# Early logit chunks taken in pairs, and late logits kept with turned signs

**Profile.** How to read it: one execution, slowest core, us unless ns; L and a number is a source line. 1 busy time by engine, 2 the same in 40 slices (tenths; PEclk the granted TensorE clock), 3 DMA queues, 4 the chain that set the end, 5 groups by cost and what they waited for, 6 DMA issues and landing times.

```text
span 394.3 us, 5808 instructions; the slowest of 8 cores (393.2 to 394.3 us)
## 1 busy us (share of the span) xinstructions
PE 379.1 (96%) x1737; PEld 271.3 (69%) x1737; DVE 277.8 (70%) x1062; ACT 244.5 (62%) x691; POOL 60.9 (15%) x82
## 2 busy tenths in 40 slices
PE   8999999999999999999999999999999999999960
PEld 6988887786886887686886887686886894333320
DVE  3388887787688698787689698787689887222242
ACT  2287788577676678577686678668585664022231
POOL 4058221231122112122000000000000000331000
PEclk9999999999999999999999999999999999999995
DMA  7994965555638665466637953426623899999919
GB/s 182 321 332 129 302 220 213 159 179 198 214 123 290 229 214 207 156 192 248 226 114 255 285 214 108 138 89 214 227 96 121 254 277 339 328 330 329 352 41 324
DMA packets 18128, 86.45 MB, mean 219 GB/s; under 512 B 4752, under 2 KB 5680, under 8 KB 9008
## 3 DMA queue, kind: packets, MB, share of 16 engines
q1 hardware_dynamic: 15504, 81.19, 61.5%
q0 software_dynamic: 1584, 3.23, 2.8%
q10 hardware_dynamic: 1008, 1.66, 1.3%
HBM read 81.26 MB, written 4.81 MB: 218 GB/s over the span
## 4 chain that ended last, share of the span: by engine, by line
PE 95%; DMA 1%; ACT 1%; DVE 0%; ACTq 0%; issue 0%
PE k_ps L881 68%; PE logit_ps L940 22%; PE k_ps L905 2%; PE score_ps L923 1%; DMA ue_raw<-ue_l 1%; ACT logits L640 1%; PE score_ps L951 0%; PE logit_ps L951 0%; ACT logits L631 0%; ACTq L644 0%; PE logit_ps L960 0%; DVE logits L832 0%; PE score_ps L993 0%; ACT chunk_factor L635 0%; DVE chunk_scale L851 0%
## 5 line engine op out<-in xcount | busy, mean ns | idle before, releaser
L564 ACT ACTIVATE k_ps<-k_ps,q_t 128x200 f32<-128x200 f32 (+20 forms) x348 | 101.2, 352 | 31.4 <-PE k_ps L881 31.2
L701 DVE SCALAR_TENSOR_TENSOR weighted<-k_ps,cat_ve,weighted 128x512 f32<-128x512 f32 (+3 forms) x78 | 56.7, 727 | 52.8 <-ACT weighted L574 37.8
L940 PE MATMUL logit_ps<-items,cat_ve 128*64 128x512 f32 (+1 forms) x416 | 86.5, 569 | 0.0
L717 DVE CUSTOM_DVE_ANT_0 x<-x,attn 128x200 f32<-128x200 f32 (+16 forms) x336 | 81.3, 304 | 0.0
L881 PE MATMUL k_ps<-x_hi_other,ue_hi 128*128 128x512 f32 (+2 forms) x196 | 75.8, 387 | 0.0
L881 PE MATMUL k_ps<-x_hi_now,ue_hi 128*128 128x512 f32 x192 | 75.7, 394 | 0.0
L881 PE MATMUL k_ps<-x_lo_other,ue_hi 128*128 128x512 f32 (+2 forms) x196 | 75.4, 385 | 0.0
L881 PE MATMUL k_ps<-x_hi_other,ue_lo 128*128 128x512 f32 (+2 forms) x196 | 75.4, 385 | 0.0
L881 PE MATMUL k_ps<-x_hi_now,ue_lo 128*128 128x512 f32 x192 | 74.8, 390 | 0.0
L881 PE MATMUL k_ps<-x_lo_now,ue_hi 128*128 128x512 f32 x192 | 74.8, 390 | 0.0
L940 PEld LDWEIGHTS logit_ps<-items,cat_ve 128*64 128x64 f32 x416 | 28.2, 137 | 52.8 <-issue 52.3
(11 more groups left out here) (122 smaller groups left out, 379.5 us busy)
## 6 DMA issues: line engine op xcount, KB each, us to landing
items<-items_l SPq DMA_DIRECT2D x48, 1024.0 KB, 12.1
x<-x_l SPq DMA_DIRECT2D x22, 1024.0 KB, 7.0
probs_out<-logits SPq DMA_DIRECT2D x7, 256.0 KB, 4.7
mask_bias<-logits POOLq DMA_DIRECT2D x1, 1562.5 KB, 11.1
mask_now<-mask_bias POOLq DMA_DIRECT2D x12, 128.0 KB, 5.5
we_raw<-we_l SPq DMA_DIRECT2D x4, 256.0 KB, 9.6
x<-x_second_l SPq DMA_DIRECT2D x2, 512.0 KB, 11.1
items<-items_end SPq DMA_DIRECT2D x4, 212.0 KB, 17.5
```

Of the source, the lines that this page charges most:

```text
L564: made = nc.scalar.activation(th[:, m, cols], th[:, m, cols], ACT.Tanh, bias=q_t[:, m, row:row + 1])
L701: nc.vector.scalar_tensor_tensor(w, th[:, m, cols], ve[:, m:m + 1], w, ALU.mult, ALU.add).then_inc(weighted_made, 1)
L717: made = nc.vector.tensor_tensor_reduce(xs, xs, attn_of(t)[:, cols], 1.0, 0.0, ALU.mult, ALU.add, pooled)
L940: made = nc.tensor.matmul(logit_ps[side * B:(side + 1) * B, bank, 0:w], cat[:, half * KT + k], items[slot][:, k, side, 0:w], start=(opens ...
```

**Old kernel.**

| | before |
|---|---|
| median time of 3 runs | 396.62 us (396.6 to 417.48) |
| the profiled execution's own time | 396.16 us |
| its span on the slowest core | 394.3 us (393.2 to 394.3 over the cores) |
| PE busy | 379.1 us (96%) |
| VectorE (DVE) busy | 277.8 us (70%) |
| ScalarE (ACT) busy | 244.5 us (62%) |
| chain that ended last | PE 95%, of it keys (L881) 68%, logit products (L940) 22% |
| HBM traffic | 218 GB/s over the span |

**Computes.**

```python
q = last_memory @ We.T                                  # 512 x 512
k = jnp.einsum('bsh,ih->bsi', all_memory, Ue)           # 512 x 200 x 512
score = jnp.einsum('bsh,h->bs', jnp.tanh(q[:, None, :] + k), Ve[0])
attn = jax.nn.softmax(score, axis=1)
ctx = jnp.einsum('bs,bsh->bh', attn, all_memory)
cat = jnp.concatenate([ctx, last_memory], axis=1)
logits = cat @ item_matrix_transpose                    # 1024 x 12500
logits = logits.at[rows, mask].set(-1000000000.0)
return jax.nn.softmax(logits, axis=1)
```

**Change tried.** The blocks behind which the 11 early chunks stand were 2, 4, 6, 8, 11, 13, 15, 18, 20, 22 and 25. They are now 4, 4, 8, 8, 13, 13, 17, 17, 20, 22 and 25. A late chunk is now written as minus the logit, minus the products, with a running minimum, so that VectorE's accumulator gives `chunk_neg_max` itself, and the instruction that turned its sign is gone. The exponential turns the sign back. `chunk_scale` is now made by ScalarE for its own pieces, and VectorE multiplies its pieces by two factors in one instruction.

```diff
-    step_of = [2 + (n * (STEPS - 3)) // (EARLY - 1) for n in range(EARLY)]
-    early_after = {t: n for n, t in enumerate(step_of)}
+    step_of = [4, 4, 8, 8, 13, 13, 17, 17, 20, 22, STEPS - 1]
+    early_after = {t: [n for n in range(EARLY) if step_of[n] == t] for t in step_of}
...
             for n, c in enumerate(late):
-                act.wait_ge(chunk_max_made, n + 1)
+                act.wait_ge(logits_out, EARLY + n + 1)
                 p = logits[:, cols_of(c)]
-                nc.scalar.activation(p, p, ACT.Exp, bias=chunk_neg_max[:, c:c + 1],
+                nc.scalar.activation(p, p, ACT.Exp, scale=-1.0, bias=chunk_neg_max[:, c:c + 1],
                                      accum_out=chunk_sum[:, c:c + 1]).then_inc(exp_made, 1)
...
-            act.wait_ge(scale_made, 1)
+            act.wait_ge(rec_made, 1)
+            nc.scalar.activation(chunk_scale[:], chunk_factor[:], ACT.Copy, scale=row_rec[:]).then_inc(act_scale_made, 1)
+            act.wait_ge(act_scale_made, 1)
...
                 if t - 1 in early_after:
-                    take_early(early_after[t - 1])
+                    for n in early_after[t - 1]:
+                        take_early(n)
...
-                nc.vector.tensor_tensor_reduce(l, l, logit_ps[:, bank, 0:widths[c]], 1.0, LEAST, ALU.add, ALU.max,
-                                               chunk_max[:, c:c + 1]).then_inc(logits_out, 1)
-                dve.wait_ge(logits_out, EARLY + n + 1)
-                nc.vector.tensor_scalar(chunk_neg_max[:, c:c + 1], chunk_max[:, c:c + 1], -1.0, None,
-                                        ALU.mult).then_inc(chunk_max_made, 1)
-
-
-            nc.vector.tensor_reduce(lane_neg_max[:], chunk_max[:], AX_X, ALU.max, negate=True).then_inc(lane_max_made, 1)
+
+                nc.vector.tensor_tensor_reduce(l, l, logit_ps[:, bank, 0:widths[c]], -1.0, LEAST_NEG, ALU.add, ALU.min,
+                                               chunk_neg_max[:, c:c + 1]).then_inc(logits_out, 1)
+
+            dve.wait_ge(logits_out, EARLY + CHUNKS)
+            nc.vector.tensor_reduce(lane_neg_max[:], chunk_neg_max[:], AX_X, ALU.min).then_inc(lane_max_made, 1)
...
-            nc.vector.tensor_scalar(chunk_scale[:], chunk_factor[:], row_rec[:], None, ALU.mult).then_inc(scale_made, 1)
-            dve.wait_ge(scale_made, 1)
...
-                    made = nc.vector.tensor_scalar(logits[:, cols], logits[:, cols], chunk_scale[:, c:c + 1], None,
-                                                   ALU.mult)
+                    made = nc.vector.tensor_scalar(logits[:, cols], logits[:, cols], chunk_factor[:, c:c + 1],
+                                                   row_rec[:], ALU.mult, ALU.mult)
...
                 if t in early_after:
-                    if early_after[t] == 0:
-
-                        pe.wait_ge(q_copied, 2)
-                    products(early_after[t])
+                    for n in early_after[t]:
+                        if n == 0:
+
+                            pe.wait_ge(q_copied, 2)
+                        products(n)
```

More of the change, by code:

```diff
@@ L81, in attention_rank @@
     FIRST_LATE = CHUNKS
-    step_of = [2 + (n * (STEPS - 3)) // (EARLY - 1) for n in range(EARLY)]
-    early_after = {t: n for n, t in enumerate(step_of)}
-    assert len(early_after) == EARLY and max(early_after) < STEPS
+    step_of = [4, 4, 8, 8, 13, 13, 17, 17, 20, 22, STEPS - 1]
+    early_after = {t: [n for n in range(EARLY) if step_of[n] == t] for t in step_of}
+    assert len(step_of) == EARLY
     slot_of = [n % RING for n in range(EARLY + RING - 1)]
@@ L165, in attention_rank @@
         both_sides = sb("both_sides", [P, P], F32)
-        chunk_max = sb("chunk_max", [P, CHUNKS], F32)
         chunk_neg_max = sb("chunk_neg_max", [P, CHUNKS], F32)
@@ L254, in attention_rank @@
         logits_out = sem("logits_out")
-        chunk_max_made = sem("chunk_max_made")
         exp_made = sem("exp_made")
@@ L263, in attention_rank @@
         rec_made = sem("rec_made")
-        scale_made = sem("scale_made")
+        act_scale_made = sem("act_scale_made")
         scaled_dve = sem("scaled_dve")
```

**Predicted.** TensorE was taken to bound the kernel, busy without a break through the blocks. Savings of 1.6 us there and 0.3 in the tail, 1.9 off 396.6, gave 394.7; plus 0.2 for a small wait, 394.9 us, range 393.9 to 396.9.

**Outcome.** About level: a run takes 0.34% less time than it did.

The changed kernel took 395.56 us (median of 42 runs) where the kernel before took 396.79 us in as many. The ratio is 0.9966, with a 95% interval of 0.995 to 0.9981: about 1.35 us faster (0.75 to 2.0), and clear of noise. The medians are over all executions, while the ratio leaves out those in which the cores of one die ran slower at a lower granted clock, so the two differ a little. A single execution moves more than the gain, so the traces are read by stretches here and not by spans.

What follows compares the result with a forecast made beforehand.

Steps and rivals of the forecast that it cites:

- That TensorE bounds the blocks and pays for changing its kind of matmul: Blocks: TensorE busy without a break; the gain there is the cost of going from key matmuls to logit products and back.
- The size of that cost: Blocks: a chunk costs 3.80 us behind a block, 3.40 in the long run; four regrouped chunks save 4 x 0.40 = 1.6 us.
- The tail: After the blocks: sign turn (0.17 us) and handover (0.02) go, VectorE's first store some 0.25 earlier, ScalarE's 0.1 later; 0.3 us counted.
- The wait that was to cost 0.2 us: Place left open ("somewhere"): a small wait, for which 0.2 us was added to the forecast time of 394.7 us.
- the slower case: Blocks: VectorE falls behind, TensorE waits about 1 us behind each of four pairs, about 398.5 us; slower by over 2%: chance 0.02.

**Why the prediction was right, and where it was off.**

**That TensorE bounds the blocks and pays for changing its kind of matmul: right, and it is the main cause.** The gain is the cost of passing from key matmuls to logit products and back. Measured, a pair takes 7.23 us where two single chunks take 7.60, which saves 0.37 us for each of four pairs: the stretch from the first score matmul to the last run of products fell from 301.51 to 300.02 us, by 1.49, on every core. With the pairs alone, and the late part as before, the kernel was 1.3 us faster (ratio 0.9968, 0.9951 to 0.9985). With the changed kernel's eight paired chunks behind neighbouring blocks 4 and 5, 8 and 9, 13 and 14, 17 and 18 instead, the stretch was 301.51 us again on all eight cores. So it is the number of passages that costs, not where the chunks stand.

**The size of that cost, predicted at 4 x 0.40 = 1.6 us: close, but from a misread row.** The 0.40 was the price of a chunk in a block of its own (3.80 us) less that of a chunk in the long run of products behind the blocks, read as 48.24 us for 14 full chunks and the narrow one, so 3.40. But the row counts 224 matmuls, 16 for each of 14 chunks: the 48.24 us hold the full chunks alone, at 3.45 us each. Read so, the sum gives 4 x 0.35 = 1.4 us. The measured 1.49 lies between the two, so the mistake cost only 0.1 to 0.2 us here, but that the 1.6 came so near is luck and no merit of the reading. A second chunk in a pair adds 7.02 - 3.58 = 3.44 us of products.

Part of the cost can be seen in the weight loads (PEld). This is the load of the last key tile, the loads of the products and the first load behind them, in the kernel before:

```profile
92.67 0.19 PEld L881 LDWEIGHTS k_ps<-x_lo_other,ue_hi 128*128 128x128 f32 x1
93.21 0.20 PEld L940 LDWEIGHTS logit_ps<-items,cat_ve 128*64 128x64 f32 x4 [0.35 <-issue]
...
96.79 0.19 PEld L881 LDWEIGHTS k_ps<-x_hi_now,ue_hi 128*128 128x128 f32 x1 [0.81 <-issue]
```

and these are the matmuls beside them:

```profile
92.89 0.39 PE L881 MATMUL k_ps<-x_lo_other,ue_hi 128*128 128x512 f32 x1
93.21 3.65 PE L940 MATMUL logit_ps<-items,cat_ve 128*64 128x512 f32 x16
96.79 0.50 PE L881 MATMUL k_ps<-x_hi_now,ue_hi 128*128 128x512 f32 x1
97.13 0.40 PE L881 MATMUL k_ps<-x_hi_now,ue_lo 128*128 128x512 f32 x1
```

Among key matmuls a weight load starts about 0.23 us ahead of its matmul (92.67 for 92.89). At both passages it starts with its matmul instead (93.21 and 96.79), and the step to the next matmul is 0.32 and 0.34 us instead of 0.23. These two steps account for 0.2 of the 0.37 us; the rest is not shown. The Trainium skill, TensorEngine Tiling (Array Packing), Key Properties, says that changing the tiling mode drains the engine; the keys use 128x128 tiles and the products 128x64 ones. The trace agrees with it as far as it goes: the loads don't run ahead there. The two kinds of matmul differ in number format too, and no run told that from the tile shape.

**The tail, predicted at 0.3 us: its steps right, its size not contradicted.** The sign turn left the path (0.19 us with its handover), VectorE began to scale 0.46 us sooner and ScalarE 0.11 us sooner, as the sum had it. What this brings at the end is known only roughly. From the last full chunk's products to the end of the span, the mean of eight cores fell from 15.18 to 14.99 us, with single cores from 14.5 to 15.5 in the two traces. The kernel with the chunks behind neighbouring blocks, which has only the late part's gain, had a ratio of 0.998 (0.9964 to 0.9996), which is 0.2 to 1.4 us; as a mean over the cores, in the executions that the ratio counts, it was 0.37 us below before.

What the prediction left out is the price of the second factor: 60 ns for each of VectorE's ten scaling instructions, 0.60 us in all, more than the 0.46 that it began sooner. VectorE's last scaling thus ends 7.46 us behind the last full chunk's products, where it was 7.32. The stores seem to hide this. Their DMA share and rate (last two columns, behind the granted clock) in four microseconds of the changed kernel's tail, stores alone:

```profile
382.00:383.00 1.00, 0.93 0.31 101
383.00:384.00 1.00, 0.50 0.96 335
388.00:389.00 1.00, 0.50 1.13 350
391.00:392.00 1.00, 0.50 0.60 205
```

Once begun, the 3.20 MB keep all DMA engines busy for about 9 us, well past VectorE's last piece at 385.7. So what should count in this tail is when the stores begin; no run showed it by itself. With one factor put back in the changed kernel, the instruction went from 0.54 to 0.48 us, but the time was too uncertain to show a difference, at a granted clock of 0.88. Behind the last bytes the span goes on for another 1.8 us on this core, and for 1.2 before; over the cores of both traces it is between 1 and 2 us, so that part is scatter and not the change. The Trainium skill, DMA: Bandwidth & Descriptors, Latency and other measured facts, lays most of a fixed cost of about 2 us on the receipt from the memory. The traces have this order of size; what the time is made of, no run here shows.

**The wait that was to cost 0.2 us, and the slower case.** The rival was that VectorE, with two PSUM banks to move behind a pair, falls behind, and TensorE waits about 1 us behind each of four pairs. This did not happen: TensorE had no wait in the blocks on any core of the changed kernel's trace, and the block behind a pair took 11.13 us like any other. The 0.2 us added for a small wait did not turn up in that trace either. But VectorE did wait, for something that the prediction never looked at: the mask that the first masked chunk needs, which a chain of scattered writes and a DMA bring in. In the traces, VectorE took up this chunk at 188.5 to 190.9 us before and, where it didn't wait, at 185.1 to 188.7 with pairs. On 5 of the 16 cores traced with pairs (the changed kernel and the one with the pairs alone) it waited for the mask for 4.9 to 9.0 us; of the 16 without pairs (before, and neighbouring blocks, where this chunk comes a block later) none waited. On those five cores the mask was in at 191.9 to 194.9 us, later than any core of the kernel before took it up, so the earlier use alone doesn't explain the waits; why the mask came so late there is open. Four of the waits, up to 6.2 us, never reached TensorE; that of 9.0 us did and made the blocks 2.5 us longer on its core. The time is that of the slowest core, so such a core matters. In the executions that the ratio counts, the kernel with the pairs alone gained 1.45 us on the mean core (394.06 to 392.61) and 1.24 on the slowest (395.09 to 393.85). In the changed kernel the mean core took 392.38 us and the slowest 393.89, so the slowest lay 1.5 us above the mean where it lay 1.0 above it before. That this difference is the mask's was not tested by itself.

**The number.** 394.9 was predicted, 395.56 measured, 0.7 us higher, inside the range of 393.9 to 396.9. About 0.2 of the 0.7 is the kernel before, whose median came out at 396.79 instead of 396.6. The predicted gain was 1.9 us less 0.2. For the mean core the traces give 1.49 + 0.2, and the executions 1.68 (394.06 to 392.38, though not timed side by side), so there the prediction fits. The timed gain, that of the slowest core, is 1.35 us (0.75 to 2.0). What is missing lies between the mean and the slowest core, and with the intervals as wide as they are it may be chance.

**What to carry to other kernels.**

Where TensorE is the bound and two kinds of matmul alternate, count the passages between them: a block's length with and without the second kind, less that kind's price in a long run, gives the cost of a round trip (here 3.80 less 3.45 gives 0.35 us, and 0.37 was measured), and grouping takes it away without touching a matmul. Check by the count of matmuls in the row what the long run holds before dividing by it. Work that is moved in time may meet what it waits for at another point: look at each load or mask that the regrouped step needs, on every core, and not only at the engine's busy share. To measure 0.4%, read a stretch between two fixed instructions: before and after it was the same to 0.02 us on all cores, while the spans of the changed kernel's cores differed by 2 us.

**What the runs showed of the hardware.**

- A second per-partition factor in VectorE's tensor_scalar cost 58 to 63 ns an instruction at 106, 256 and 512 columns alike.
- The same kernel took 396.75 us in one set and 430.32 in another, on another chip, with a granted clock of about 0.985 and 0.88 as means over the cores. Whether it was the chip or the occasion was not tested. In the slower set the blocks' stretch was 325 to 330 us in the four kernels traced and differed by up to 4 us between cores of one run, while at 1.00 it was the same to 0.1 us on all cores of a kernel, but for the one core whose mask came 9.0 us late.
- Going from key matmuls (128x128 tiles) to logit products (128x64 tiles) and back cost 0.37 us each time. At both passages the weight load started together with its matmul, where it leads by 0.23 us among key matmuls.
